# Loads from a scratch one step after their stores, and a subtraction on VectorE, in a long convolution

## The diff under test

SyncE stores a window's blocks in step `k` and issues the loads of those blocks at the start of step `k + 1`. VectorE turns the blocks in quarters 1 and 2 rather than 0 and 1, ScalarE rounds them in quarters 2 and 3 rather than 1 and 2, and VectorE makes the rest that GpSimd made.

```diff
-            def move_blocks(w, i):
+            def store_blocks(w, i):
                 eng.wait_ge(blocks_turned, w * 2)
                 eng.dma_start(blocks[i] <- V[i]).then_inc(blocks_out, 16)
+            def load_blocks(w, i):
                 eng.wait_ge(blocks_out, w * 16)
                 for a in range(4):
                     eng.dma_start(W[i][QUAD * a:QUAD * (a + 1)] <- blocks[i, :, a, :]).then_inc(blocks_in[i], 16)
...
             def step(k, u, q):                                   # SyncE
-                if exists(k, 2) and not first(k):
-                    eng.wait_ge(u_split, k * 2 + 2)
+                if exists(k, 1) and not first(k):
+                    eng.wait_ge(u_split, k * 2 + 1)
+                    load_blocks(k + 1, (u + 1) % 2)
...
-                    move_blocks(k + 2, u % 2)
+                    store_blocks(k + 2, u % 2)
...
-                if exists(k, 1) and not first(k):                # GpSimd
-                    for g in range(2):
-                        eng.wait_ge(u_hi_done, k * 2 + (g + 1))
-                        eng.tensor_tensor(split_blocks(u + 1, 1, g), moved_blocks(u + 1, g), split_blocks(u + 1, 0, g).bitcast(F32),
-                                          ALU.subtract).then_inc(u_split, 1)
...
-                    if exists(k, 1) and not first(k) and d in (1, 2):   # ScalarE
-                        if d == 1:
+                    if exists(k, 1) and not first(k) and d >= 2:
+                        if d == 2:
                             eng.wait_ge(blocks_in[(u + 1) % 2], gathers(quad_of(k, q), u, 1) * 64)
-                        u_hi(u + 1, d - 1)
+                        u_hi(u + 1, d - 2)
...
-                        if d < 2:                                # VectorE
-                            if d == 0:
+                        if d in (1, 2):
+                            if d == 1:
                                 eng.wait_ge(x_loaded[(u + 2) % UNROLL], (landings(quad_of(k, q), u, 2) + 1) * 16)
                                 if not first(k):
                                     eng.wait_ge(blocks_in[u % 2], gathers(quad_of(k, q), u, 0) * 64)
-                            turn_blocks((u + 2) % UNROLL, d)
+                            turn_blocks((u + 2) % UNROLL, d - 1)
...
+                    if exists(k, 1) and not first(k) and d >= 2:
+                        eng.wait_ge(u_hi_done, k * 2 + (d - 1))
+                        tt(split_blocks(u + 1, 1, d - 2), moved_blocks(u + 1, d - 2), split_blocks(u + 1, 0, d - 2).bitcast(F32),
+                           ALU.subtract).then_inc(u_split, 1)
```

More of the change, by code:

```diff
@@ L371, in T_of @@
                 return TPK[:, r, i, 0:CH]
-            def move_blocks(w, i):
+            def store_blocks(w, i):
                 eng.wait_ge(blocks_turned, w * 2)
-                scratch = blocks[i, :, :, :]
-                eng.dma_start(scratch.rearrange("p a n -> p (a n)"), V[i][:, :, :, :].rearrange("p a m b -> p (a m b)")).then_inc(blocks_out, 16)
+                eng.dma_start(blocks[i, :, :, :].rearrange("p a n -> p (a n)"),
+                              V[i][:, :, :, :].rearrange("p a m b -> p (a m b)")).then_inc(blocks_out, 16)
+            def load_blocks(w, i):
                 eng.wait_ge(blocks_out, w * 16)
@@ L380, in move_blocks @@
                     eng.dma_start(W[i][QUAD * a:QUAD * (a + 1), :, :, :].rearrange("p i m b -> p i (m b)"),
-                                  scratch[:, a, :].rearrange("(i p) n -> p i n", i=4)).then_inc(blocks_in[i], 16)
+                                  blocks[i, :, a, :].rearrange("(i p) n -> p i n", i=4)).then_inc(blocks_in[i], 16)
             store_k(0, 0)
```

## The program it belongs to

```
dtA = (-exp(log_A_real) + 1j * A_imag) * exp(log_dt)[:, None]
Cs  = (C[..., 0] + 1j * C[..., 1]) * (exp(dtA) - 1) / A
K   = 2 * einsum('hn,hnl->hl', Cs, exp(dtA[:, :, None] * arange(2048))).real
u   = x * (arange(2048) < length)[:, None, :]
y   = irfft(rfft(u, 4096) * rfft(K, 4096))[..., :2048] + u * D[:, None]
out = x + y * mask
```

## Baseline

| | before |
|---|---|
| median of 3 runs | 2044.4 us (2042.29 to 2045.09) |
| the profiled execution, its time | 2053.15 us |
| its span | 2051.4 us |
| PE busy | 1715.8 us, 84% |
| VectorE (DVE) busy | 1350.9 us, 66% |
| GpSimd (POOL) busy | 1090.5 us, 53% |
| ScalarE (ACT) busy | 957.9 us, 47% |
| DMA, mean over the span | 214 GB/s |
| chain that ended last | DMA blocks<-v 45%, DMA out<-x 29%, SPq L380 10% |

### One profiled run, no edit

One profiled execution on the slowest core, in us unless ns is written; L12 is line 12 of the kernel. 1 busy time (PEld: TensorE's weight loads), 2 busy tenths in 40 slices (PEclk: granted clock), 3 DMA queues, 4 the chain that ended last, 5 costly groups with the idle time before them and its releaser, 6 DMA issues.

```text
span 2051.4 us, 43336 instructions
## 1 busy us (share of the span) xinstructions
PE 1715.8 (84%) x11148; PEld 1613.8 (79%) x11148; DVE 1350.9 (66%) x3545; ACT 957.9 (47%) x2961; POOL 1090.5 (53%) x1788
## 2 busy tenths in 40 slices
PE   4888888888888888888888888888888888888888
PEld 3878777787777877788887888778888787877787
DVE  7666666666666666666666666666667666667664
ACT  3444444444444444444444454444445444444443
POOL 4455554555545555455565556555655554555551
PEclk9999999999999999999999999999999999999999
DMA  3666767766676667666776677676767666676775
GB/s 118 201 204 210 218 212 210 224 215 215 209 224 215 221 214 225 212 217 220 229 217 221 211 229 226 207 226 215 229 218 223 225 216 223 216 221 213 227 220 178
DMA packets 172911, 439.79 MB, mean 214 GB/s; under 512 B 21089, under 2 KB 123746, under 8 KB 140386
## 3 DMA queue, kind: packets, MB, share of 16 engines
q1 hardware_dynamic: 172898, 439.63, 68.1%
HBM read 234.49 MB, written 205.06 MB: 214 GB/s over the span
## 4 chain that ended last, share of the span: by engine, by line
DMA 74%; SPq 17%; issue 4%; PE 2%; DVE 2%; ACT 0%; DVEq 0%; POOL 0%; ACTq 0%; POOLq 0%
DMA blocks<-v 45%; DMA out<-x 29%; SPq L380 10%; SPq L357 4%; SPq L398 3%; PE ps_y L862 2%; SPq L413 0%; DMA x<-in_x 0%; SPq L375 0%; SPq L356 0%; SPq L409 0%; PE ps_state L939 0%; DMA w<-blocks 0%; DVE dve_prod L307 0%; DVE u1lo L747 0%
## 5 line engine op out<-in xcount | busy, mean ns | idle before, releaser
L862 PE MATMUL ps_y<-readout_decay,state 128*128 128x384 f32 (+1 forms) x2688 | 671.0, 358 | 152.3 <-DVE state L811 139.5
L862 PEld LDWEIGHTS ps_y<-readout_decay,state 128*128 128x128 f32 x2688 | 424.5, 191 | 214.8 <-DVE state L811 212.2
L811 DVE TENSOR_TENSOR state<-ps_state,state 128x128 fp32r<-128x128 f32 x896 | 255.2, 285 | 408.5 <-ACT state L575 400.7
L862 PE MATMUL ps_y<-toeplitz_proj_k,u1hi 128*128 128x256 f32 (+2 forms) x2048 | 465.4, 310 | 2.2 <-issue 2.2
L862 PE MATMUL ps_y<-toeplitz_proj_k,u0hi 128*128 128x256 f32 (+2 forms) x2048 | 466.0, 310 | 0.0
L817 DVE COPY_PREDICATED x<-mask,ps_y 128x256 f32<-128x256 uint8 x1024 | 448.7, 438 | 0.4 <-issue 0.4
L569 ACT ACTIVATE state_t<-ps_y 128x128 f32<-128x128 f32 x896 | 246.8, 275 | 418.8 <-PE ps_y L862 418.8
L491 POOL TENSOR_TENSOR u0lo<-w,u0hi 128x512 fp32r<-128x512 f32 x126 | 177.0, 1404 | 498.0 <-ACT u0hi L549 498.0
L575 ACT ACTIVATE state<-ps_state 128x128 fp32r<-128x128 f32 x896 | 243.8, 272 | 303.2 <-PE ps_state L939 303.0
L939 PE MATMUL ps_state<-ident,state_t 128*128 128x128 f32 x896 | 256.6, 286 | 153.5 <-ACT state_t L569 150.1
L491 POOL TENSOR_TENSOR u1lo<-w,u1hi 128x512 fp32r<-128x512 f32 x128 | 177.7, 1388 | 357.9 <-ACT u1hi L549 357.9
(11 more groups left out here) (139 smaller groups left out, 1948.0 us busy)
## 6 DMA issues: line engine op xcount, KB each, us to landing
x<-in_x SPq DMA_DIRECT2D x127, 1024.0 KB, 6.7
out<-x SPq DMA_DIRECT2D x127, 1024.0 KB, 4.6
blocks<-v SPq DMA_DIRECT2D x127, 512.0 KB, 7.5
w<-blocks SPq DMA_DIRECT2D x508, 128.0 KB, 2.7
toeplitz_proj_k<-k_pad SPq DMA_DIRECT2D x256, 128.0 KB, 3.8
k_pad<-toeplitz_proj_k SPq DMA_DIRECT2D x128, 32.0 KB, 2.5
x<-in_x SPq DMA_DIRECT2D x2, 512.0 KB, 4.9
out<-x SPq DMA_DIRECT2D x1, 512.0 KB, 4.3
```

Of the source, the lines that this page charges most:

```text
L811: eng.tensor_tensor(S[:, pn % 4, 1, :], ps_state[pn % 2][:, 0:P], S[:, pn % 4, 0, :].bitcast(F32), ALU.subtract).then_inc(s_split, 1)
L862: ins = eng.matmul(dst, lhs[i == 2], rhs[i == 1], start=first and i == 0, stop=i == 2, skip_group_check=True)
```

## A guess before measuring

The prediction took SyncE's serial DMA order to bound the kernel before, and compute engines, chiefly TensorE, after: 13.04 us work plus 0.9 gaps, a step of about 13.95, saves 1.29 us times 127; 2044 - 164 = 1880 us, range 1825 to 1950.

## Measured

Change in run time: -10.3%.

| | before | after |
|---|---|---|
| median | 2045.92 us (8 runs, 2042.29 to 2056.01) | 1836.6 us (8 runs, 1832.33 to 1838.33) |
| ratio, 95% interval | | 0.8967 (0.8949 to 0.8985) |
| span of the profiled execution | 2051.4 us | 1835.8 us |
| PE busy | 1715.8 us, 84% | 1685.0 us, 92% |
| DVE busy | 1350.9 us, 66% | 1409.1 us, 77% |

A forecast was written before the change was run, and what follows sets the result against it.

The forecast's parts named there:

- the DMA circle: SyncE's queue before the change: block store, four loads, matrix store, output store and window load in series, 15.27 us per step.
- The new step: Whole step after the change: 13.04 us of TensorE's mean work plus 0.9 us of gaps, about 13.95 us.
- 0.9 of gaps: TensorE's gaps per step after the change, 0.9 us added to its mean work of 13.04 us.
- The saving per step: Whole step, before against after: 1.29 us saved, times 127 steps 164 us.
- ScalarE's wait for the loads: ScalarE's (ACT's) wait of 2.2 us for the block loads, forecast to mostly close.
- the turn's wait for its window: Wait of the block turning for its window, 1.93 us, forecast to mostly close.
- VectorE would carry 1.4 us more per step: VectorE takes two subtractions per step from GpSimd, about 1.4 us, making its mean 10.2 + 1.4 = 11.6 us.
- The strongest way to the other side: Loads queue behind the output store, blocks' circle becomes 16.2 us, kernel takes 2165 us; slower was given 0.04.
- a circle, at about 13 us: The blocks' own path: turn 0.7, store 7.3, four issues 1.7, landing 2.7, rounding 0.6 us, about TensorE's work.

## Afterwards

### Why the forecast held in its mechanism and was short in its size

**The main cause.** SyncE issues every DMA in program order, and the kernel before put two full landings into that order in each step: the block store had to land before its loads could be issued, and the output store, issued behind them, had to land before the next window load. Between 500 and 1500 us of the trace the loads waited 455.5 us for the block store. The change takes that one wait out of the circle. With the loads alone put back behind their store, and the other two parts of the change kept, the kernel took 0.9976 of the time of before (2007.37 against 2011.08 us), and the wait was back at 465.3 us. So the late issue is the cause of practically the whole gain; it does need the later quarters beside it, as the last of the steps below shows.

**That the DMA circle set the step, and compute would set it afterwards: mostly right.** TensorE's busy share went from 84 to 92% of the span, and SyncE now waits for VectorE in every step. But the DMAs did not leave the chain altogether; 38% of it is still landings, 25% that of the loads. What closes a step now runs through both: from the output store's issue over the four load issues and their landing to ScalarE's rounding pass, 7.88 us in one step of the trace, and from there over the compute engines to the next output store, 5.97 us.

**The new step, forecast at 13.95 us (13.04 of TensorE's work and 0.9 of gaps): right, in part by luck.** It measured 13.99 us, the mean of 71.5 steps, of which TensorE was busy 13.08 us (935.3 us in 71.5 steps) and idle 0.90 us. The work was read from the trace; the 0.9 us was put down without a source, while the wait that turned out to hold part of it, ScalarE's for the loads, was expected to close.

**The saving per step, forecast at 1.29 us: this is the term that was mis-sized.** 13.95 and 1.29 make a step of 15.24 us before, which is that of a few neighbouring steps of the trace (15.27 us one, 15.21 the mean of four), and they were among its short ones: the mean over 1000 us is 15.66 us (eight instructions of one kind per step, 511 of them). So the saving was 1.67 us, and 127 times that is 212 us (measured 209.3), not 164. The step that was read holds a block store that landed in 7.29 us and an output store that landed in 4.54; over 1000 us of the chain the means are 7.57 and 4.65 us, the longest 9.52 and 6.51. The two differences, 0.28 and 0.11 us, are nearly all of the 0.42 us that was missing. In a circle that little but landings and issues fill, each such delay lengthens its step in full, so a typical step understates the mean. Three block stores in a row in the chain of the kernel before, at an earlier place of its trace:

```profile
634.02 7.30 DMA blocks<-v
...
649.27 9.52 DMA blocks<-v
...
666.88 7.43 DMA blocks<-v
```

The step that begins at 649.27 takes 17.6 us, the one before it 15.25. Once the landing has most of a step to hide in, the same delays mostly cost nothing: 10.6 us of waiting for block stores in 1000 us.

**That ScalarE's wait for the loads would mostly close: wrong.** It was 1.98 us per step (126.4 us in 64 steps) and is 1.28 us (92.1 us in 72). The loads are issued right behind the 1 MB output store and now land in 4.9 us rather than 2.7. With half of each output store left out, the wait fell to 11.3 us in 76 steps, 0.15 us each, and the kernel took 1717.68 us, 4.4% less than the changed kernel with its subtraction on GpSimd took on that chip. That the turn's wait for its window would close was right: 102.8 us in 1000 us before, 0 after.

**That VectorE would carry 1.4 us more per step: right for the subtractions, wrong for the sum.** Two of them take 1.37 us. But VectorE's busy time grew from 10.38 us per step (663.1 us in 63.9 steps) to 10.83 us only (774.7 us in 71.5), since other instructions became shorter, one from 666 to 466 ns, another from 592 to 162 ns. The second goes with GpSimd's subtraction: with that put back on GpSimd it took 543 ns, and the like operation ahead of it 1157 ns. The first does not: it took 424 ns there, so what shortened it was not isolated. With the subtraction alone put back on GpSimd the kernel was 0.7% slower than the changed kernel (1800.96 against 1789.03 us on one chip), so the move is a small gain of its own, now that the queue does not set the step alone.

**The strongest way to the other side, loads that queue behind the output store and a circle of 16.2 us: its first half happened, its price did not come due.** The forecast called turn, store, load issues, landing and rounding a circle, at about 13 us without the output store and 16.2 us with it. By the changed kernel's own medians this path takes 0.7 + 6.3 + 2.6 + 4.9 + 0.6 = 15.1 us, in a step of 13.99. So it is no circle that has to fit into one step: the window that is turned in one step is rounded in the next, with two buffers for it. Nor do the two landings add up. In one step of the trace the block store was issued 5.7 us ahead of the output store, and that is most of its 6.3 us.

A loss by the same queueing does come when the consumer stays early. With turning, rounding and subtraction back in their old quarters and the loads still late, the kernel took 2296.28 us, 1.143 times the time of before. The circle is another one, without the block store: from the output store's issue to the rounding pass 7.4 us, 3.5 us of them ScalarE's wait for the loads, and then 9.7 us of the step before the next output store can be issued. In the changed kernel the rounding stands a quarter later, and 5.97 us are left behind it. Of the 2296 us a part is TensorE's granted clock, 0.89 there and 1.00 in the changed kernel. So the later quarters gain nothing by themselves (with the loads put back they were kept, and the time was that of before), but the late loads need them.

The Trainium skill's page "DMA: Bandwidth & Descriptors", section "Rules for kernel authors", advises to issue a DMA early, compute, and wait on its semaphore late, and to wait on the first DMA's semaphore before one that reads what it wrote. The second rule was kept before and after; moving the dependent issue into the next step follows the first, and the 455.5 us of waiting that became 10.6 us agree with it.

### What to carry to other kernels

When one queue issues all transfers in program order, follow the chain once around: a landing that it passes through is paid in full in each step, unless the issue that waits for it is moved to a place where the landing is over. Look at the consumer as well: the same reordering, with the turning and the rounding left in their old places, made this kernel 14% slower rather than 10% faster. And divide a long stretch by a counted instruction to get the length of a step; a step picked from the timeline can miss the slow landings, which a serial circle pays in full (0.42 of 15.66 us here).

### What the runs showed of the hardware that was not expected

- GpSimd's operations hold up VectorE's small ones. An operation of VectorE on 64x4 elements that takes 0.17 us in the changed kernel took 1.16 us with the subtraction back on GpSimd. It began at 1047.01, during a GpSimd subtraction of 1.29 us, and ended at 1048.17, the subtraction at 1048.14; the mean over 19 of them was 1157 ns, against 167 ns. The Trainium skill's page "SBUF — State Buffer", section "Who interferes with whom", describes an exclusive lock on a port pair that VectorE and GpSimd share: when VectorE runs in a mode that uses both of its ports, whichever engine issues first holds the pair for its whole instruction, and the other blocks fully. The end times above agree with that; the mode of this operation can't be seen in the trace, and that these delays make up the 0.7% was not shown by a run.
- The same change was worth 10.3% in the first measurement and 11.5% in a later one, where the kernel before took 2023.24 us and not 2045.92 (ratios 0.8967 and 0.8850, intervals apart). That the chip makes the difference was not tried. Where it was worth more, the changed kernel's output store landed in 4.6 us by the median, and its loads in 4.5 us, against 5.0 and 4.9 us. The shorter landings fit a kernel which still waits for them.
- TensorE's granted clock does not follow from its idle time per step alone. Between 500 and 1500 us it was 0.89 in the slowest kernel, where TensorE was idle 3.0 us of each 17.6 us step, with single waits of up to 4.5 us. It was 0.97 with the loads put back (idle 1.9 of 15.4 us), and yet 1.00 in the kernel before (idle 2.4 of 15.66 us) and in the changed one (0.90 of 13.99 us). What tells the second from the third was not tried.
